# The routing chain of a mixture-of-experts kernel in another order: slot numbers in two halves, slot list and first x transposed inside the last group

**Trace summary.** One profiled execution on the slowest core, in us unless ns is written; L12 is line 12 of the kernel. 1 busy time (PEld: TensorE's weight loads), 2 busy tenths in 40 slices (PEclk: granted clock), 3 DMA queues, 4 the chain that ended last, 5 costly groups with the idle time before them and its releaser, 6 DMA issues.

```text
span 1183.6 us, 25353 instructions
## 1 busy us (share of the span) xinstructions
PE 1125.7 (95%) x7109; PEld 988.3 (84%) x7110; DVE 870.8 (74%) x1943; ACT 739.1 (62%) x1507; POOL 499.6 (42%) x457
## 2 busy tenths in 40 slices
PE   4999979999999799999999999999999999999992
PEld 4788866899999788898888889888888988888881
DVE  7687753875333488888888888888888888888861
ACT  3222243223222388888888888888888888888861
POOL 4445310007777444443444434343444435344423
PEclk9999989999999899999999999999999999999996
DMA  4453251114444388888888888888888888888838
GB/s 175 139 196 125 97 194 42 55 54 135 134 145 127 91 266 255 251 269 242 270 255 266 256 251 265 246 270 256 263 258 260 259 249 273 248 271 257 261 50 142
DMA packets 70558, 240.14 MB, mean 203 GB/s; under 512 B 13407, under 2 KB 15583, under 8 KB 61630
## 3 DMA queue, kind: packets, MB, share of 16 engines
q1 hardware_dynamic: 38494, 169.73, 42.8%
q0 software_dynamic: 32032, 70.01, 23.8%
HBM read 193.39 MB, written 48.46 MB: 204 GB/s over the span
## 4 chain that ended last, share of the span: by engine, by line
PE 80%; POOL 9%; issue 4%; DVE 3%; DMA 2%; ACT 1%; POOLq 0%; SPq 0%; DVEq 0%; ACTq 0%
PE PS L1562 25%; PE PS L1579 23%; PE PS L1564 12%; POOL slot_token L534 7%; PE PS L1304 4%; PE PS L1306 4%; PE PS L1305 4%; PE PS L1505 4%; PE PS L1452 2%; PE PS L1410 1%; PE PS L1334 1%; PE PS L1361 1%; DMA rows<-x_rows 1%; PE PS L1402 1%; POOL out L579 1%
## 5 line engine op out<-in xcount | busy, mean ns | idle before, releaser
L1562 PE MATMUL PS<-xT,parts 128*128 128x384 f32 (+1 forms) x1536 | 434.4, 354 | 1.8 <-DVE xT L1215 1.8
L1564 PE MATMUL PS<-xT,parts 128*128 128x192 f32 (+1 forms) x1536 | 387.0, 252 | 0.0
L561 POOL DMA_INDIRECT out<-ot,tokc x128 | 186.2, 1454 | 383.4 <-ACT ot L746 349.7
L1210 DVE TENSOR_TENSOR parts<-raw,parts 128x704 fp32r<-128x704 f32 (+2 forms) x448 | 337.1, 798 | 1.7
L685 ACT ACTIVATE parts<-raw 128x704 fp32r<-128x704 f32 (+2 forms) x448 | 299.8, 711 | 0.0
L1562 PEld LDWEIGHTS PS<-xT,parts 128*128 128x128 f32 (+1 forms) x1536 | 275.6, 179 | 12.9 <-issue 2.0
L1564 PEld LDWEIGHTS PS<-xT,parts 128*128 128x128 f32 (+1 forms) x1536 | 279.5, 182 | 2.8
L1579 PE MATMUL PS<-parts,actC 128*96 128x512 f32 (+1 forms) x1152 | 281.3, 397 | 0.0
L1579 PEld LDWEIGHTS PS<-parts,actC 128*96 128x96 f32 (+1 forms) x1152 | 181.3, 162 | 72.4 <-DVE actC L1252 0.5
L546 POOL DMA_INDIRECT xg<-token_rows,gtok x128 | 136.9, 1070 | 51.6 <-issue 38.4
L534 POOL DMA_INDIRECT slot_token<-tok_id,slot_of x96 | 95.9, 999 | 136.7 <-DVE slot_of L1122 107.7
(11 more groups left out here) (213 smaller groups left out, 1479.6 us busy)
## 6 DMA issues: line engine op xcount, KB each, us to landing
raw<-wgu SPq DMA_DIRECT2D x64, 1408.0 KB
raw<-wdA SPq DMA_DIRECT2D x64, 512.0 KB, 6.5
raw<-wdB SPq DMA_DIRECT2D x64, 192.0 KB, 7.6
xrow<-x_rows SPq DMA_DIRECT2D x8, 1024.0 KB, 6.5
token_rows<-rows SPq DMA_DIRECT2D x4, 1152.0 KB
raw<-ctxT SPq DMA_DIRECT2D x4, 1024.0 KB, 9.9
out<-xrow SPq DMA_DIRECT2D x8, 512.0 KB, 2.9
out<-fb POOLq DMA_DIRECT2D x8, 512.0 KB, 12.6
```

The source lines that it names most:

```text
L561: pool.indirect_dma_start(out, bass.IndirectOffsetOnAxis(ap=tokc[:, par, c:c + 1], axis=0), ot[:, par, c, :], None, bounds_check=T - 1, oo ...
L1210: v.tensor_tensor(w_part(par, 1, lo, n, r), raw[0:r, par * WE + lo:par * WE + lo + n], w_part(par, 0, lo, n, r).bitcast(F32), ALU.subtract ...
L1562: mm(PS[0:r, b0 + u, 0:2 * CAP], w_part(par, 0, lo, r), xT[:, par, k, :, :].rearrange("p t n -> p (t n)"), start=(k == 0), stop=False)
L1564: last = mm(PS[0:r, b0 + u, 0:CAP], w_part(par, 1, lo, r), xT[:, par, k, 0, :], start=False, stop=(k == KH - 1))
```

**Starting point.**

- time, median of 3 runs: 1185.44 us (1185.02 to 1185.91)
- profiled execution, its own time: 1185.32 us
- its span: 1183.6 us
- PE busy: 1125.7 us, 95% of the span
- DVE, ACT, POOL busy: 74%, 62%, 42%
- scatter L534 on POOL: 96 transfers, 999 ns mean
- POOL's wait for the slot numbers, 230 to 420 us: 107.7 us
- granted clock of TensorE, mean: 0.982

**Reference program.**

```python
scores = jax.nn.softmax(x @ gate_weight.T, axis=-1)
group_scores = scores.reshape(T, NG, E // NG).max(axis=-1)
_, gidx = jax.lax.top_k(group_scores, TG)
...
topk_w, topk_i = jax.lax.top_k(tmp_scores, K)
flat = topk_i.reshape(-1)
oh = jax.nn.one_hot(flat, E, dtype=jnp.int32)
pos = jnp.sum(jnp.cumsum(oh, axis=0) * oh, axis=-1) - 1
slot = flat * C + jnp.minimum(pos, C - 1)
buf = jnp.zeros((E * C, H), x.dtype).at[slot].set(x[tok]).reshape(E, C, H)
g = jnp.einsum('ech,emh->ecm', buf, Wg)
u = jnp.einsum('ech,emh->ecm', buf, Wu)
out = jnp.einsum('ecm,ehm->ech', jax.nn.silu(g) * u, Wd).reshape(E * C, H)
yk = out[slot].reshape(T, K, H)
y = jnp.sum(yk * topk_w[..., None], axis=1)
shared = jax.nn.silu(x @ Sg.T) * (x @ Su.T) @ Sd.T
return (y + shared).reshape(B, S, H)
```

**Patch.** The slot numbers are computed and announced in two halves (`s_slot` 1 and 2), and the scatter waits for the second half at its middle. The sum of exponentials and the probabilities move from the second group's gaps to the third's, behind the slot numbers; the counts, the position tests and the slot products move up by as much. To keep `z1` (the exponentials) until then, intermediate results go to other buffers. On TensorE, `count` and `ranks` follow products 2 and 3 of the second group in place of 3 and 5. In the last group the transpose of the slot list stands ahead of product 5, its use on VectorE behind m = 4, and the transposes of the first expert's x stand between the down products of q = 0 and q = 1.

```diff
             for i in range(NTOK):
+                if i == NTOK // 2:
+                    pool.wait_ge(s_slot, 2)
                 for k in range(TOPK):
                     pool.indirect_dma_start(slot_token, ...
...
             def is_last():
-                rlink(v.tensor_tensor(z1[:, :, 0:E], pos, by_expert(cm1), ALU.is_equal))
+                rlink(v.tensor_tensor(z7[:, :, 0:E], pos, by_expert(cm1), ALU.is_equal))
...
             def token_slots(tiles):
-                each(lambda i: v.max(key8[:, i, :], z7[:, i, 0:E]), tiles)
-
-            def slot_ids():
-                rlink(v.tensor_scalar(none8[:, :, :], key8[:, :, :], 0.0, float(NOSLOT), ALU.is_le, ALU.mult))
-                v.scalar_tensor_tensor(slot_of[:, :, :], key8[:, :, :], -1.0, none8[:, :, :],
+                each(lambda i: v.max(key8[:, i, :], z3[:, i, 0:E]), tiles)
+
+            def slot_ids(tiles):
+                half_ = slice(tiles[0], tiles[-1] + 1)
+                rlink(v.tensor_scalar(none8[:, half_, :], key8[:, half_, :], 0.0, float(NOSLOT), ALU.is_le, ALU.mult))
+                v.scalar_tensor_tensor(slot_of[:, half_, :], key8[:, half_, :], -1.0, none8[:, half_, :],
                                        ALU.add, ALU.add).then_inc(s_slot, 1)
...
-                    [lambda: prefixes(2), lambda: prefixes(3), exp_sum, probabilities, counts, nothing,
-                     within, is_last, last_past, last_chosen, slot_number],
-                    [kept, kept_slots, lambda: token_slots(early), lambda: token_slots(late), slot_ids,
+                    [lambda: prefixes(2), lambda: prefixes(3), counts, within, is_last, last_past,
+                     last_chosen, slot_number, kept, kept_slots],
+                    [lambda: token_slots(early), lambda: (slot_ids(early), token_slots(late)),
+                     lambda: (slot_ids(late), exp_sum()), probabilities,
                      kept_weights, row_weights, past, past_weights]]
...
                     if m < len(routing):
                         routing[m]()
+                    if not more and m == 4:
+                        slot_lists()
...
-                else:
-                    slot_lists()
...
                 for q in range(GROUP):
                     for m in range(MSW):
                         whole(q, m)
+                    if q == 0 and between is not None:
+                        between()
...
                 for m in range(6):
+                    if not more and m == 5:
+                        pe.wait_ge(s_lc, 16)
+                        nc.tensor.transpose(PS[0:HC, 0, 0:2 * E], slot_list[:, :], ident[:, :]).then_inc(s_lct, 1)
                     gate_up(g, gp, m)
+                    if isinstance(g, int) and g == 1 and m == 2:
+                        count()
                     if isinstance(g, int) and g == 1 and m == 3:
-                        count()
-                if isinstance(g, int) and g == 1:
-                    ranks()
+                        ranks()
                 if more:
                     turn_group(g + 1, 1 - gp)
                     down(g, gp)
                 else:
-                    pe.wait_ge(s_lc, 16)
-                    nc.tensor.transpose(PS[0:HC, 0, 0:2 * E], slot_list[:, :], ident[:, :]).then_inc(s_lct, 1)
-                    down(g, gp)
-                    turn_x(0, 0)
+                    down(g, gp, lambda: turn_x(0, 0))
```

More of the change, by code:

```diff
@@ L1094, in within @@
                 dve.wait_ge(s_cm1, 1)
+                dve.wait_ge(s_exp, 1)
                 v.scalar_tensor_tensor(z0[:, :, 0:E], pos, float(CAP - 1), mask[:, :, :], ALU.is_lt, ALU.mult)
             def is_last():
-                rlink(v.tensor_tensor(z1[:, :, 0:E], pos, by_expert(cm1), ALU.is_equal))
+                rlink(v.tensor_tensor(z7[:, :, 0:E], pos, by_expert(cm1), ALU.is_equal))
             def last_past():
-                rlink(v.scalar_tensor_tensor(z3[:, :, 0:E], pos, float(CAP - 1), z1[:, :, 0:E], ALU.is_ge, ALU.mult))
+                rlink(v.scalar_tensor_tensor(z3[:, :, 0:E], pos, float(CAP - 1), z7[:, :, 0:E], ALU.is_ge, ALU.mult))
             def last_chosen():
-                rlink(v.tensor_tensor(z1[:, :, 0:E], z3[:, :, 0:E], mask[:, :, :], ALU.mult))
+                rlink(v.tensor_tensor(z4[:, :, 0:E], z3[:, :, 0:E], mask[:, :, :], ALU.mult))
             def slot_number():
@@ L1111, in kept @@
             def kept():
-                rlink(v.tensor_tensor(z4[:, :, 0:E], z0[:, :, 0:E], z1[:, :, 0:E], ALU.add))
+                rlink(v.tensor_tensor(z7[:, :, 0:E], z0[:, :, 0:E], z4[:, :, 0:E], ALU.add))
             def kept_slots():
-                rlink(v.tensor_tensor(z7[:, :, 0:E], z4[:, :, 0:E], z5[:, :, 0:E], ALU.mult))
+                rlink(v.tensor_tensor(z3[:, :, 0:E], z7[:, :, 0:E], z5[:, :, 0:E], ALU.mult))
             def token_slots(tiles):
-                each(lambda i: v.max(key8[:, i, :], z7[:, i, 0:E]), tiles)
-            def slot_ids():
-                rlink(v.tensor_scalar(none8[:, :, :], key8[:, :, :], 0.0, float(NOSLOT), ALU.is_le, ALU.mult))
-                v.scalar_tensor_tensor(slot_of[:, :, :], key8[:, :, :], -1.0, none8[:, :, :],
+                each(lambda i: v.max(key8[:, i, :], z3[:, i, 0:E]), tiles)
[3 more added lines that the diff above has]
+                v.scalar_tensor_tensor(slot_of[:, half_, :], key8[:, half_, :], -1.0, none8[:, half_, :],
                                        ALU.add, ALU.add).then_inc(s_slot, 1)
@@ L1129, in row_weights @@
             def row_weights():
-                v.tensor_tensor(rows[:, :, H:H + E], z3[:, :, 0:E], z1[:, :, 0:E], ALU.add).then_inc(s_roww, 1)
+                v.tensor_tensor(rows[:, :, H:H + E], z3[:, :, 0:E], z4[:, :, 0:E], ALU.add).then_inc(s_roww, 1)
             def past():
-                rlink(v.tensor_tensor(z4[:, :, 0:E], mask[:, :, :], z0[:, :, 0:E], ALU.subtract))
+                rlink(v.tensor_tensor(z7[:, :, 0:E], mask[:, :, :], z0[:, :, 0:E], ALU.subtract))
             def past_weights():
-                v.tensor_tensor(over_w[:, :, :], z4[:, :, 0:E], z2[:, :, 0:E], ALU.mult).then_inc(s_over, 1)
+                v.tensor_tensor(over_w[:, :, :], z7[:, :, 0:E], z2[:, :, 0:E], ALU.mult).then_inc(s_over, 1)
             def slot_lists():
@@ L1149, in row_index @@
                                 float(T - 1), None, ALU.min).then_inc(s_gt, 1)
-            def nothing():
-                pass
             before_b2 = [largest, shifted, floored]
@@ L1446, in gate_up, with down @@
                 last.then_inc(s_gu, 1)
-            def down(g, gp):
+            def down(g, gp, between=None):
                 def whole(q, m):
```

**Effect.** New time over old: 0.9957, so close to no change.

| | before | after |
|---|---|---|
| time, median of six runs each | 1184.99 us | 1179.88 us |
| lowest to highest | 1183.94 to 1185.91 us | 1178.64 to 1182.11 us |
| profiled execution, its own time | 1185.32 us | 1179.44 us |
| its span | 1183.6 us | 1177.7 us |
| PE busy | 1125.7 us | 1121.8 us |

The ratio is 0.9957, with a 95% interval of 0.9946 to 0.9968: 5.1 us faster.

The account below looks back on a forecast made before the run. TensorE was taken to set the time in the shared-expert stage. Waits of 6.6 us removed, less 3.0 us for rows and 0.4 us ahead of the down products, leave 3.2 us gained: 1182.2 us, range 1179.0 to 1184.0 us.

Parts of the forecast that it names:

- the slot numbers come some 8.8 us earlier: Shared-expert stage: first half of the slot numbers written near 259.2 instead of 268.0, so the scatter ends some 8.8 us earlier.
- the list is then in place: Last group: slot list ready when TensorE asks, one product earlier than before, removing the 4.8 us wait.
- 6.6 us of waits go: TensorE, shared expert to first expert: waits of 4.8 us for the slot list and 1.8 us for x's split vanish.
- 3.0 us come for the rows: Middle of the down products: TensorE arrives near 396.4, gathered rows land near 399.4, a new wait of about 3.0 us.
- 0.4 us ahead of the down products: TensorE just before the down products: some 0.4 us lost.
- 3.2 us stay: Net gain at TensorE between shared expert and first expert: 6.6 - 3.0 - 0.4 = 3.2 us.
- The first gather was put at 3.25 us: First gather of rows for the first expert: issued at 393.7, taking 3.25 us as in the kernel before.
- the second was put at 2.1 us from issue to landing: Second gather of the first expert's rows: an estimated 2.1 us from issue to landing, so rows land near 399.4.
- a first gather of about 1 us would bring nearly 5.5 us: Alternative case for the first expert's rows: first gather takes about 1 us, and nearly 5.5 us would be won.
- it hides the split's 1.8 us: Last group: x's split moves behind half of the down products, hiding TensorE's 1.8 us wait for it.
- a late gather would be the way to a slower kernel: Down products: late list, gather still late, row wait grows to 10 us, time 1188.5 us; chance of slower 0.04.
- the gain reaches the end: After the first expert: moved vector work keeps its size and stage C runs on TensorE, so the gain should reach the end.

**Why the prediction held, and where its sum was off.**

The main cause of the measured 5.1 us: the first expert's x reaches TensorE earlier, because the slot list is early and VectorE turns it into row numbers ahead of its last product of the stage. TensorE's idle time between the shared expert and the first expert falls from 6.6 us (4.8 for the slot list, 1.8 for the split of x) to 3.2 us (2.9 for the gathered rows, 0.3 ahead of the down products), and with it one of two stretches at half clock goes. Both parts are needed: with the early slot numbers alone the kernel took 1182.76 us, with the changes inside the last group alone 1184.05, with both 1179.88, against 1185 before; and with everything but VectorE's early use of the list it took 1184.01 us. The measured time lies in the predicted range, but the forecast was 1182.2 us, a gain of 3.2 us: its path was right, the price that it put on a wait was not.

Point by point:

- That the slot numbers come some 8.8 us earlier and the list is then in place: it was so. The first half is written 10.0 us earlier, of which about 1.2 us is a lead that the whole execution has by then (VectorE's first split of the third group starts at 254.38 in place of 255.57), and the list is loaded some 4 us before it is transposed. What the prediction did not have is that the scatter would be shorter too, so that it ends 11.9 us earlier.
- That 6.6 us of waits go, 3.0 us come for the rows and 0.4 us ahead of the down products, so that 3.2 us stay: the new waits measured 2.9 and 0.3 us, so the waits alone gave 3.4 us. That the 3.0 us came out was luck, by two errors that cancel. The first gather was put at 3.25 us, as in the kernel before, and took 1.00 us, now that it ran ahead of VectorE's four weight splits; the second was put at 2.1 us from issue to landing, a figure given without a row, and took 3.97 us. The prediction also said that a first gather of about 1 us would bring nearly 5.5 us. The gather did take 1.00 us and the gain was 5.1, but not in that way: the wait for the rows stayed at 2.9 us.
- The term that was missing is the clock. The sum priced waits at their length. Before, the 30 down products behind the list wait took 8.09 us, against 7.10 us at full clock in the changed kernel with x transposed behind them, and the first expert, from its first product to the next transposes, took 416.88 - 408.58 = 8.30 us, against 410.73 - 404.00 = 6.73 us after: 1.0 and 1.6 us of slow work behind two waits. After, the row wait left one such stretch, 0.5 us in the transposes and 1.1 us in the products against the same kernel with that wait filled with unused products, which took 1178.19 us. That is about 1.0 us more gain than the waits. From VectorE's split of the last but one gate-and-up product (m = 4) of the last group to the third expert, the kernel after took 4.67 us less in all; 3.4 and 1.0 leave some 0.3 us, which no row settles; the transposition of the list, 0.45 us by itself in the chain of before, now lies among products, which may be part of it.
- Also left out was the wait of 0.6 us for the counts in the second group, which the earlier counts removed. The 4.67 us and this make 5.3 us, beside the 5.1 us of the medians. The 5.9 us between the two profiled spans hold another 0.9 us that was there before the change acts, less some 0.3 us behind the third expert.
- That moving the transposes of x in between the down products is a gain, since it hides the split's 1.8 us: this did not hold. With the transposes back behind the down products and all else changed, the kernel took 1177.50 us against 1179.88. Some 1.2 us of the difference are seen in the trace, a wait of 1.8 us for the split in place of the 2.9 us for the rows. The prediction saw the wait for the rows, and set it against the whole, but not against the one move that caused it.
- That a late gather would be the way to a slower kernel, with 10 us of wait and 1188.5 us: its own sum gives 1189.2 us for that (6.6 - 10 - 0.4 = -3.8). It did not come about; with VectorE's early use of the list undone, the gather was late, the wait was 6.6 us and the time 1184.01 us, still not above that of the kernel before.
- That the gain reaches the end: it did. From the third expert's transposes to the last one's, both kernels step by 11.53 us an expert (703.1 us before and 703.5 after), and the span behind the last is 52.0 us before and 51.9 us after.

The TensorE page of the Trainium skill (TensorE: Matmul & The Clock Gate, Part 1: The HAM clock gate) states that the clock of the array is granted at a half or at the full level, set by how busy it has lately been. The rows agree: windows that lie wholly inside such a stretch show 0.50 and those outside 1.00 (0.57 is a window across the step), and in both kernels filling the wait with products brought the clock behind it to 1.00.

**What to carry to other kernels.**

When a wait of the bottleneck engine is for the end of a chain, take the whole chain on to the next use of the data, and look at each hand-over in it: here the place of two short instructions on VectorE, which is not the bottleneck, was worth some 4 us. A transfer issued from an idle engine can still be late, because what releases it stands behind other work of another engine (2.1 us here), and slow while that work runs (3.25 us in place of 1.00); move the instruction that releases it ahead of that work. Place a consumer behind the time its data can land, even if an older wait then stays: 1.8 us of wait at the end cost less than 2.9 us in the middle, and a wait of TensorE should be priced with the slow stretch that can stand behind it (from nothing to over 2 us in these kernels).

**What the runs showed of the hardware that was not expected.**

In four kernels the first gather began 0.9 us into VectorE's four weight splits, which run back to back (each with two inputs in the on-chip memory); it took 3.25 us in all four, and ended 0.88 to 0.89 us after the last split. Ahead of the splits it took 1.00 us. But in the other four kernels a later gather began during the same splits and was not held to their end. In the kernel after, one began just as the splits did (393.31 against 393.23) and took 1.66 us, and the next, still among them, 1.28. With the last group alone changed, one began 0.25 us after the splits and took 1.48 us, as its timelines of VectorE and GpSimd show:

```profile
400.96 3.30 DVE L1210 TENSOR_TENSOR parts<-raw,parts 128x704 fp32r<-128x704 f32 x4 [0.25 <-ACT parts L685]
...
401.21 1.48 POOL L546 DMA_INDIRECT xg<-token_rows,gtok  x1 [0.30 <-issue]
```

What decides between the two stays open. The Trainium skill (SBUF — State Buffer, "SBUF: two separate sides") states that VectorE and GpSimd share a pair of ports to this memory, as an exclusive lock for the length of an instruction. The four gathers of 3.25 us would fit such a lock if it stayed with VectorE through all four splits; the shorter ones among the same splits do not fit that. So that it is this lock is not shown, and no run took the splits away by themselves.

The wait of 1.8 us for the split of x was followed by half clock in the kernel before (0.50 from 410 to 413 us) and in the changed kernel with x transposed behind the down products (0.50 from 401 to 404 us), and by full clock in the kernel before with the list wait filled with unused products (1.00 from 408 to 413 us). So whether a short wait has such a price was not the same from kernel to kernel, and what decides it stays open.
